# A graph attention layer: one half of each group's copies moves from SyncE's queue to ScalarE's

## The diff under test

The copies of half 2g+3 are issued by ScalarE in its body for group g, after the exponentials, the rescale factor and the key load, and before the edge scores go out. Those of half 2g+4 stay with SyncE, and so do the first three halves and the single batch of the last half. Each side reads the places and the counts of landed gathers into registers of its own. The waits of a batch are the same as before.

```diff
@@ SyncE, body(g)
                         if t < NTG:
                             store_edges(t)
-                        for h in (2 * g.n + 3, 2 * g.n + 4):
-                            if h < 2 * NG:
-                                copies(h, range(GS // BATCH if h < 2 * NG - 1 else 1))
-
+                        if second:
+                            copies(2 * g.n + 4)
+                        if g.n + 2 == NG:
+                            copies(2 * NG - 1, range(1))
@@ ScalarE
+                    def copies(h):
+                        act.wait_ge(s["vals"], h - 2)
+                        for b in range(GS // BATCH):
+                            n = h * (GS // BATCH) + b
+                            if n == 3 * (GS // BATCH):
+                                act.wait_ge(s_landed, 4)
+                            _, ready = nc.values_load_multi_w_load_instructions(
+                                ready_row[:, n * READY:(n + 1) * READY], engines=[mybir.EngineType.Activation], min_val=16 * BLK, max_val=16 * BLK * -(-NB_TILES // READY))
+                            _, places = nc.values_load_multi_w_load_instructions(
+                                place_row[:, n * BATCH:(n + 1) * BATCH], engines=[mybir.EngineType.Activation], min_val=0, max_val=RING - 1,
+                                skip_runtime_bounds_check_because="the front masks the places with the ring's length less one")
+                            act.wait_ge(s["copied"], 16 * BATCH * n)
+                            for q, landed in enumerate(ready):
+                                act.wait_ge(s_g[q], landed)
+                            for j, place in enumerate(places):
+                                act.dma_start(halves[:, h % 3, b * BATCH + j, :], ring[:, ds(place, 1), :].rearrange("p o r -> p (o r)")).then_inc(s["copied"], 16)
@@ ScalarE, body(g)
                         if second:
                             load_keys(g + 2)
+                            copies(2 * g.n + 3)
                         if g.n + AHEAD < NTG:
                             edge_scores_out(g.n + AHEAD)
```

## The computation

```python
h = (relu(layernorm(x)) @ W_node.T).reshape(N, 4, 32)
e = (edge_attr @ W_edge.T).reshape(E, 4, 32)
att = sum(concat([h[src], h[dst], e], -1) * a, -1)
att = where(att > 0, att, 0.2 * att)
m = maximum(segment_max(att, dst), 0.0)
ex = exp(att - m[dst])
denom = segment_sum(ex, dst) + (num_edges - deg)[:, None] * exp(-m)
w = ex / denom[dst]
out = x + segment_sum(w[:, :, None] * h[src], dst).reshape(N, 128)
```

## The kernel as it stood

| what | before |
|---|---|
| median of 3 runs (lowest to highest) | 2976.32 us (2968.89 to 2998.68) |
| profiled execution: time | 3003.85 us |
| profiled execution: span | 3002.1 us |
| GpSimd busy | 1533.1 us (51%) |
| VectorE busy | 1442.9 us (48%) |
| TensorE matmuls busy | 1239.4 us (41%) |
| ScalarE busy | 558.4 us (19%) |
| indirect gathers (line 157) | 1563, 951 ns of GpSimd each |
| DMA queue with SyncE's copies | 191.42 MB, 20.6% of 16 engines |

### Profiler output for the unedited kernel

How to read it: one execution, slowest core, us unless ns; L and a number is a source line. 1 busy time by engine, 2 the same in 40 slices (tenths; PEclk the granted TensorE clock), 3 DMA queues, 4 the chain that set the end, 5 groups by cost and what they waited for, 6 DMA issues and landing times. The chain is left out here.

```text
span 3002.1 us, 30563 instructions
## 1 busy us (share of the span) xinstructions
PE 1239.4 (41%) x7205; PEld 926.3 (31%) x7205; DVE 1442.9 (48%) x3419; ACT 558.4 (19%) x629; POOL 1533.1 (51%) x1634
## 2 busy tenths in 40 slices
PE   5434434434434334334344344443344434324435
PEld 5213323323323223223233233332233323323323
DVE  8334445345345445344345354453444544534548
ACT  6211212112111112112112112121111111211213
POOL 6645555455454555554545455555545545455540
PEclk9766666666656666566666566666666666656667
DMA  7544444344334444344434344344344443433335
GB/s 229 150 128 115 128 112 134 105 113 134 105 107 117 120 110 137 107 113 129 106 101 139 106 126 120 110 137 111 103 123 120 122 132 98 117 87 92 104 90 165
DMA packets 333239, 360.72 MB, mean 120 GB/s; under 512 B 57725, under 2 KB 289565, under 8 KB 320135
## 3 DMA queue, kind: packets, MB, share of 16 engines
q1 hardware_dynamic: 272231, 191.42, 20.6%
q0 software_dynamic: 50304, 107.57, 15.7%
q10 hardware_dynamic: 10528, 59.78, 6.2%
HBM read 229.63 MB, written 18.57 MB: 83 GB/s over the span
## 5 line engine op out<-in xcount | busy, mean ns | idle before, releaser
L157 POOL DMA_INDIRECT gath<-node_table,src_i x1563 | 1486.8, 951 | 1374.7 <-DMA gath<-gath 884.1
L979 PE MATMUL bank<-vals,onehot 128*128 128x137 f32 x1992 | 438.4, 386 | 270.7 <-issue 187.3
L979 PEld LDWEIGHTS bank<-vals,onehot 128*128 128x128 f32 x1992 | 407.5, 286 | 311.6 <-issue 243.3
L979 PE MATMUL ps_oht<-vals,onehot 128*128 128x137 f32 x1328 | 302.5, 391 | 196.0 <-issue 168.6
L1191 DVE TENSOR_TENSOR zs<-gath,te 128x128 f32<-128x128 f32 x52 | 19.7, 379 | 747.9 <-DMA gath<-gath 620.6
L1334 DVE TENSOR_TENSOR acc<-acc,bank 128x411 f32 x374 | 197.9, 529 | 349.6 <-remote 212.2
L979 PEld LDWEIGHTS ps_oht<-vals,onehot 128*128 128x128 f32 x1328 | 280.0, 291 | 220.4 <-issue 199.2
L970 PE MATMUL bank<-block_1h,zero_b 128*128 128x411 bf16 x311 | 115.3, 422 | 503.5 <-DVE acc L1334 301.2
L1061 ACT ACTIVATE bank<-arg 128x128 f32<-128x128 f32 x52 | 14.6, 281 | 1445.9 <-DVE arg L1266 1296.5
L1334 DVE TENSOR_TENSOR acc<-acc,ps_oht 128x411 f32 (+1 forms) x248 | 131.6, 531 | 274.9 <-remote 187.2
L1278 DVE TENSOR_TENSOR vals<-gath,bank 128x2048 f32<-128x2048 f32 x104 | 236.7, 2276 | 0.0
(11 more groups left out here) (240 smaller groups left out, 1259.2 us busy)
## 6 DMA issues: line engine op xcount, KB each, us to landing
gath<-gath SPq DMA_DIRECT2D x1656, 66.0 KB
onehot_t<-key_rows ACTq DMA_DIRECT2D x52, 1024.0 KB
eattr<-edge_attr_in SPq DMA_DIRECT2D x43, 1024.0 KB
gath<-node_table,src_i POOLq DMA_INDIRECT x1563
node_table<-onehot SPq DMA_DIRECT2D x13, 462.0 KB, 3.5
acc<-x_in SPq DMA_DIRECT2D x10, 448.0 KB, 5.6
edge_s<-edge_scores SPq DMA_DIRECT2D x11, 256.0 KB
edge_scores<-edge_out SPq DMA_DIRECT2D x43, 64.0 KB
```

Of the source, the lines that this page charges most:

```text
L157: nc.gpsimd.indirect_dma_start(out=ring[:, t % RING, :], out_offset=None, in_=table, in_offset=bass.IndirectOffsetOnAxis(ap=src_i[:, t:t + ...
L979: last = T.matmul(at, onehot[:, a, j, :], vals[:, a, j, :], start=not wide, stop=j == BATCHES[b][-1])
```

## On the chip

New time over old: 1.0455, so slower.

The change made the kernel slower: 3117.5 us against 2977.62 us (medians of 10 executions each), a ratio of 1.0455 with a 95% interval of 1.0416 to 1.0495. The profiled execution has a span of 3115.3 us against 3002.1 us.

The account below looks back on a forecast made before the run. Bound by a loop between VectorE and the copies, not a busy engine. 4.5 us in half of 50 groups, 112 us, less hand-overs: 2976 - 106 = 2870 us, range 2765 to 2985.

Parts of the forecast that it names:

- ScalarE can carry it, because it sat 1296.5 us waiting for VectorE's arguments: On ScalarE, taking over the copies: claimed affordable, since it waited 1296.5 us for VectorE's arguments, 28.8 us a time.
- The strongest way to the other side: ScalarE stands in copies, edge scores and one-hot late, TensorE's sums held: 4 us lost, 2 won; 3075 us; slower 0.16.
- as predicted (2.6 us): From a half's last products to ScalarE's first copy into the freed half: 2.6 us, its work of preparing the batch.
- 7.1 us: Before the change, in one group, from the half's products at 1535.79 to the first copy at 1542.86.
- 4.5 us in half of the groups: Earlier start of ScalarE's copies, counted in full for half of the 50 groups: 112 us, less a little for hand-overs.
- 13.7 us of waiting that another queue doesn't shorten, most likely for gathers: SyncE between its store at 1584.21 and first copy at 1597.90; gain counts only where the ring already holds the rows.

## Review

### Why the prediction was wrong

The forecast was 2870 us, a gain of 106 us; the kernel took 3117.5 us, 140 us more than before.

The main cause: the copies stand ahead of the edge scores in ScalarE's program (TensorE computes these scores for a later group, and ScalarE copies them out of PSUM), so the scores leave ScalarE only when the last of the 16 copies is issued. TensorE's next work, the slot targets (short matmuls for a later group), uses the same bank of PSUM and waits for that copy. Behind them in TensorE's program stand the last sums of the group's first half, and VectorE needs these as soon as it has scored the next group. TensorE thus gets to them only when the copies have set GpSimd gathering again, and VectorE's wait then ends, as a rule, only behind that run of gathers: in one group after 14.5 us, 3.4 us behind the last gather. From VectorE's scores of a group to the products that free its first half, the waits for sums grew from 6.5 to 23.3 us a group, and in the whole kernel from 584 to 1115 us.

Three runs show that the order of the work is the cause. With the edge scores put ahead of the copies on ScalarE, the kernel took 2953 us (0.988 of before). With nothing changed but TensorE's order, sums ahead of slot targets, it took 2948 us (0.988), though the scores were as late as ever. And with all copies back on SyncE but the scores held back until a half had landed, a loss of the same kind was there without any second queue (1.033). That the long waits belong to the gathers was seen when memsets took their place: with the scores just as late, VectorE waited 1.67 us a group for sums instead of 23.3, and in one group 0.69 us for the sums that cost 14.5 us with gathers. That kernel was still 4.5% slower than the kernel before without gathers (2023.57 against 1936.08 us), with most of its loss in another place, 71 of 92 us over groups 3 to 43 in each fourth round, where TensorE waits for ScalarE's late slot targets.

Point by point:

- "ScalarE can carry it, because it sat 1296.5 us waiting for VectorE's arguments": this step failed. It was true of ScalarE's time: its idle time ahead of the exponentials shrank from 1446 to 769 us and was no bottleneck. It says nothing of the work behind the copies. ScalarE took up the edge scores only behind the sixteenth copy (in one group at 1565.03, the copies being issued from 1551.93 to 1564.93), so what counts is who waits for the next instruction of its program, and here TensorE did. The sum of the prediction thus had no term for VectorE's part of the loop, from scores to products, and this part grew by 16.6 us a group.
- The strongest way to the other side that the prediction named was this mechanism, late edge scores and TensorE's sums held back, but it priced it at 4 us a group lost and 2 us won. Measured were 16.6 us lost on VectorE's part of the loop and 13.4 us won on the copies' part. Its time, 3075 us, was nearer than the forecast; the mistake was to take it for the less likely case.
- The gain was there and larger than forecast. The first copy into a freed half came 2.67 us behind the products that free it, as predicted (2.6 us), but from 14.25 us on average and not from 7.1 us; 11.6 us a group were won where 4.5 us in half of the groups were counted.
- The prediction counted the gain in half of the groups only, because in one group SyncE was through with its store at 1584.21 and copied first at 1597.90: "13.7 us of waiting that another queue doesn't shorten, most likely for gathers". That was wrong. SyncE spent most of it on reading its registers, slowly, before it came to its waits for gathers. The kernel before, SyncE's register loads ahead of the batch whose first copy went out at 1597.90 (count, shortest/median/longest ns, first and last start us):

```profile
L825 SPq TENSOR_LOAD <-rows_i x1: 495/495/495, 1584.3 to 1584.3; - x1
...
L829 SPq TENSOR_LOAD <-rows_i x1: 696/696/696, 1592.2 to 1592.2; - x1
```

and in the kernel after the same two loads on ScalarE, ahead of the copy at 1551.93:

```profile
L1065 ACTq TENSOR_LOAD <-rows_i x1: 484/484/484, 1549.5 to 1549.5; - x1
...
L1067 ACTq TENSOR_LOAD <-rows_i x1: 727/727/727, 1550.9 to 1550.9; - x1
```

  From the first load to the second pass about 8 us on SyncE and 1.4 us on ScalarE, and to the first copy 13.6 and 2.4 us. SyncE's preparation fell into a run of gathers (GpSimd, the kernel before):

```profile
1576.40 0.95 POOL L157 DMA_INDIRECT gath<-node_table,src_i  x1 [6.64 <-DMA gath<-gath]
...
1595.65 0.94 POOL L157 DMA_INDIRECT gath<-node_table,src_i  x1 [0.30 <-issue]
```

  ScalarE's, in this pair, fell between two runs. Over groups 3 to 43 the preparations of the same half that began in a run took a median of 10.74 us on SyncE before (33 of them) and 2.43 us on ScalarE after (15); outside a run it was 2.50 us (8) and 2.43 us (26).

- SyncE's part was missed: it waits for the edge scores too, to store them, before it copies its own half. With the store put behind the copies the kernel took 3054 us (1.024), so this is up to half of the loss; VectorE's waits for sums stayed, 22.25 us a group against 6.5 before.
- The second queue by itself did next to nothing for the copies: 16 of them took a median of 12.76 us from first to last issue on SyncE before, and 12.74 us on ScalarE after (15.90 and 14.24 us on average). The Trainium skill, page "DMA: Bandwidth & Descriptors", section "Issuing engines are not separate DMA queues", says that starting DMAs on several engines saves only the sequencer's time to start them; the trace agrees for the copies themselves, with the two numbers above. What ScalarE's queue won lies ahead of the first copy.

What stays open: how a run of gathers slows SyncE's instructions and keeps VectorE waiting for TensorE's sums. The runs show that it takes the gathers, but not whether GpSimd's work on an indirect DMA or the traffic of the gathers does it. Open, too, is where the rest of the longer waits comes from: with the edge scores ahead of the copies they were still 13.6 us a group from scores to products, with the sums ahead of the slot targets 11.3 us, against 6.5 before. The runs without gathers also had a higher granted TensorE clock (0.738 against 0.645 of full speed, averaged over the span and so between its levels of 1.2 and 2.4 GHz), which is far too little to make 14.5 us out of 0.69. The wait of each fourth round without gathers was read from the trace and not tried by itself.

### What to carry to other kernels

Before work is moved to an engine with idle time, list what stands behind the new place in that engine's program and who waits for each of those instructions; idle time is no slack for them. Put an instruction that another engine needs ahead of a long series of issues: here moving the edge scores one step up, or TensorE's sums one step up, turned a loss of 4.5% into a gain of 1.2%. Price a late release by the stretch it lands in, not by the length of the work alone.

### What the runs showed of the hardware

While GpSimd issues indirect gathers one after the other (1.25 us apart), many instructions of TensorE and of SyncE start in steps of about 0.70 us or multiples of it. Counted from the traces, from 300 us after the start to 200 us before the end, steps of 0.66 to 0.76 or 1.36 to 1.50 us make up 498 us of TensorE's time and 1234 us of SyncE's in the kernel before, 384 and 995 us of it within runs of at least three gathers; in the same kernel without gathers it is 19 and 143 us. VectorE has 17 us of them and ScalarE 7 us; with copies on its queue ScalarE has 118 us in the kernel after, so it isn't free of them. With this goes that the preparation of a batch that began in a run took a median of 10.74 us on SyncE and 2.43 us on ScalarE, and that issuing from ScalarE won more than expected.

TensorE's long waits are another matter. In the kernel after, over the same time, 319 of 544 recorded ends of sums lie within runs of gathers, but only 84 of 507 updates of their semaphore; 139 of these follow the one before within 0.2 us, closer than any two recorded ends (0.23 us), and without gathers no two updates do. Of VectorE's 86 waits for sums of over 1.5 us, 73 ended outside a run, half of these 3.34 to 3.55 us behind its end. So a sum that falls into a run of gathers reaches VectorE, as a rule, only behind the run; whether the sum or its update is held up is open.
